# Reordered transposes and products in the opening, and a last layer norm by chunk, on two engines

### Which function is being tuned?

```python
# x: 4 sequences x 2048 tokens x 256; 1024 tokens per core
qkv = x @ qkv_w.T + qkv_b;  q, k, v = split(qkv, 3)      # 16 wide
wei = where(tril, q @ k.T, 0)                            # causal, no softmax
x1 = layernorm(x + tile(wei @ v, 16) @ proj_w.T + proj_b)
shared = sum over 2 experts of gelu(x1 @ up.T) @ down.T  # 128 wide
gate = top 4 of softmax(x1 @ router_w.T), else 0         # 16 experts
routed = sum over 16 experts of (gelu(x1 @ up.T) * gate) @ down.T
return layernorm(x1 + shared + routed)
```

### What does the change do?

In the opening, the residual transposes of tile 1 are spread: chunks 0 and 1 after the first two x1 chunks of tile 0 are transposed, chunk 2 after the other two, chunk 3 where all four stood. The low part of unit 0's up product goes ahead of the transposes of the logits. The product across the state of tile 0 goes ahead of its residual. Chunk 1 of tile 1's down sum goes to another bank, `acc[0]`, and for it TensorE waits until two chunks of tile 0 are summed. At the end all goes by chunk; ScalarE centres and scales chunks 0 and 1, VectorE normalises 2 and 3; the -1/2 power is taken of three columns and then of one; the output is issued as chunks 0 and 1, chunk 2, chunk 3.

```diff
         pre_kv_done, b_kept_done = sem("pre_kv_done"), sem("b_kept_done")
         still, logits_done = sem("still"), sem("logits_done")
         neg_done, centred, x1_by_act = sem("neg_done"), sem("centred"), sem("x1_by_act")
+        neg2_done, centred2, out_by_act = sem("neg2_done"), sem("centred2"), sem("out_by_act")
         rt_hi_done, rt_split = sem("rt_hi_done"), sem("rt_split")
         head_sum_done, quads_done, wst_ps, wst_hi_done, wst_split = (
             sem(n) for n in ("head_sum_done", "quads_done", "wst_ps", "wst_hi_done", "wst_split"))
...
         tokens = [slice(c * P, (c + 1) * P) for c in range(NCH)]
         widths = [slice(h * P, (h + 1) * P) for h in range(KH)]
         PAIRS = ((0, 2), (2, 4))
-        ENDING = ((0, 2), (2, 3), (3, 4))
+        ENDING = ((0, 1), (1, 2), (2, 3), (3, 4))
+        LAST_BY_ACT = (0, 1)
+        CLOSING = ((0, 3), (3, 4))
 
         def wait(eng, s, count):
 
...
         X1_DVE = NCH - len(BY_ACT)
         BY_POOL = ((0, 0), (0, 1), (1, 1), (2, 0), (2, 1))
 
-        sums = [[(acc[0], 0), (acc[0], 1), (acc[1], 0), (acc[1], 1)], [(m0, 0), (m0, 1), (m1, 0), (m2, 0)]]
+        sums = [[(acc[0], 0), (acc[0], 1), (acc[1], 0), (acc[1], 1)], [(m0, 0), (acc[0], 0), (m1, 0), (m2, 0)]]
 
         def summed_up(t, c):
 
...
             for p in range(NT):
                 spread_gates(p)
 
-            for q in range(NT):
-                for a, b in PAIRS if q < NT - 1 else ENDING:
-                    sp.wait_ge(ln2.done, NCH * q + b)
-                    sp.dma_start(out_v[q][:, a:b, :], out_tok[:, a:b, :]).then_inc(out_dma, 16)
-            sp.wait_ge(out_dma, 16 * (len(PAIRS) + len(ENDING)))
+            for a, b in PAIRS:
+                sp.wait_ge(ln2.done, b)
+                sp.dma_start(out_v[0][:, a:b, :], out_tok[:, a:b, :]).then_inc(out_dma, 16)
+            n = len(LAST_BY_ACT)
+            sp.wait_ge(out_by_act, n)
+            sp.dma_start(out_v[NT - 1][:, 0:n, :], out_tok[:, 0:n, :]).then_inc(out_dma, 16)
+            for a, b in ENDING[n:]:
+                sp.wait_ge(ln2.done, NCH + b - n)
+                sp.dma_start(out_v[NT - 1][:, a:b, :], out_tok[:, a:b, :]).then_inc(out_dma, 16)
+            sp.wait_ge(out_dma, 16 * (len(PAIRS) + 1 + len(ENDING) - n))
 
         @block.gpsimd
         def _(pool):
...
             split_low(*BY_POOL[4])
             for a, b in PAIRS:
                 rstd(ln2, 0, a, b)
-            for a, b in ENDING:
+            for a, b in CLOSING:
                 rstd(ln2, NT - 1, a, b)
 
         @block.scalar
...
             tile(1)
             high(NT - 1, NE - 1)
 
+            act.wait_ge(neg2_done, 1)
+            act.wait_ge(out_dma, 16 * len(PAIRS))
+            for c in LAST_BY_ACT:
+                act.activation(out_tok[:, c, :], total(c), ACT.Identity, bias=neg_mean[:, c:c + 1]).then_inc(centred2, 1)
+            act.wait_ge(ln2.rstd_done, NCH + CLOSING[0][1])
+            for c in LAST_BY_ACT:
+                act.wait_ge(centred2, c + 1)
+                act.activation(out_tok[:, c, :], out_tok[:, c, :], ACT.Copy, scale=ln2.rstd[:, c:c + 1]).then_inc(out_by_act, 1)
+
         @block.tensor
         def _(pe):
             def warm(n, ps, of):
...
                 elif u == 0:
 
                     pe.wait_ge(ln1.done, X1_DVE + NCH)
-                if u < NE - 1:
+                if u == 0 and t > 0:
+                    down_chunks(t, u, range(1))
+
+                    pe.wait_ge(summed, 2)
+                    mm = down_chunks(t, u, range(1, NCH))
+                elif u < NE - 1:
                     mm = down_chunks(t, u, range(NCH))
                 else:
                     for a, b in PAIRS:
...
                 lgt_part(0, 0)
                 pe.wait_ge(x1lo_done, KH)
                 lgt_part(0, 1).then_inc(lgt_ps, 1)
-                residual(1, range(NCH))
+                residual(1, (3,))
+                up_part(0, 0, 1).then_inc(up_done, 1)
                 front_logits(0)
                 front_proj(1)
-                up_part(0, 0, 1).then_inc(up_done, 1)
                 up(0, 1)
                 up(0, 2)
                 front_gatet(0)
...
             front_ds(0)
             prefix_state(1)
             proj_stack()
-            residual(0, (0, 1))
             front_across(0)
-            residual(0, (2, 3))
+            residual(0, range(NCH))
             front_qkv(1)
             front_proj(0)
             keep(6, up_ps[1])
             front_tok(1)
             front_scores(1)
             front_x1t(0, (0, 1))
+            residual(1, (0, 1))
             front_ds(1)
             front_x1t(0, (2, 3))
+            residual(1, (2,))
             front_within(1)
             front_across(1)
             opening()
...
                 pe.wait_ge(lo_done, NE * (NT - 1) + u + 1)
                 return down_chunks(NT - 1, u, range(a, b))
 
-            for u in range(NE - LAG, NE - 1):
-                last_down(u, *ENDING[0])
-
-            last_down(NE - LAG, *ENDING[1])
-            last_down(NE - 1, *ENDING[0]).then_inc(acc_done, 1)
-            for u in range(NE - LAG + 1, NE):
-                mm = last_down(u, *ENDING[1])
-            mm.then_inc(acc_done, 1)
-            for u in range(NE - LAG, NE):
-                mm = last_down(u, *ENDING[2])
-            mm.then_inc(acc_done, 1)
+            for c in range(2):
+                for u in range(NE - LAG, NE - 1):
+                    last_down(u, c, c + 1)
+            for c in range(2):
+                last_down(NE - 1, c, c + 1).then_inc(acc_done, 1)
+            for c in range(2, NCH):
+                for u in range(NE - LAG, NE):
+                    mm = last_down(u, c, c + 1)
+                mm.then_inc(acc_done, 1)
 
         @block.vector
         def _(dve):
...
             low(NT - 1, NE - 1)
 
             q = NT - 1
-            for n, (a, b) in enumerate(ENDING):
-                dve.wait_ge(acc_done, 2 + n)
-                back_add(q, a, b)
-                if n > 0:
-                    moments(ln2, q, *ENDING[n - 1])
-                back_stats(q, a, b)
-                if n > 0:
-                    var_eps(ln2, q, *ENDING[n - 1])
-            moments(ln2, q, *ENDING[-1])
-            var_eps(ln2, q, *ENDING[-1])
+
+            def closing_add(c):
+                dve.wait_ge(acc_done, 2 + c)
+                back_add(q, c, c + 1)
+
+            for c in range(2):
+                closing_add(c)
+                back_stats(q, c, c + 1)
+            closing_add(2)
+            moments(ln2, q, *PAIRS[0])
+            back_stats(q, 2, 3)
+            a, b = LAST_BY_ACT[0], LAST_BY_ACT[-1] + 1
+            dve.wait_ge(ln2.moments_done, NCH * q + b)
+            dve.tensor_scalar(neg_mean[:, a:b], ln2.moments[:, a:b, 0], -1.0, None, ALU.mult).then_inc(neg2_done, 1)
+            moments(ln2, q, 2, 3)
+            var_eps(ln2, q, *CLOSING[0])
+            closing_add(3)
+            back_stats(q, 3, 4)
+            moments(ln2, q, 3, 4)
+            var_eps(ln2, q, *CLOSING[1])
 
             dve.wait_ge(out_dma, 16 * len(PAIRS))
-            for a, b in ENDING:
+            for a, b in ENDING[len(LAST_BY_ACT):]:
                 normalise(ln2, q, a, b, total, out_tok)
 
 
```

### What did one profiled run look like?

The page is one execution under the profiler, slowest core; times in us unless marked ns, Lnnn a source line. Parts: engine busy times, 40 slices in busy tenths (PEclk is TensorE's granted clock), DMA queues, the critical chain, the costliest instruction groups (busy, mean ns, idle before and its releaser), DMA issues.

```text
span 137.7 us, 2419 instructions; the slowest of 8 cores (137.0 to 137.7 us)
## 1 busy us (share of the span) xinstructions
PE 129.8 (94%) x918; PEld 113.9 (83%) x918; DVE 82.7 (60%) x203; ACT 69.5 (51%) x123; POOL 18.7 (14%) x29
## 2 busy tenths in 40 slices
PE   6999999999899999999999999999999999999920
PEld 6877776778788999888889998999889998999920
DVE  2025278898966968752955435679554544545491
ACT  4034598989946445639364543353534444353100
POOL 7000035949200000000000000022000000000040
PEclk9999999999999999999999999999999999999998
DMA  5899999500899800180001378951300000000004
GB/s 93 206 297 310 315 335 331 199 5 10 170 134 294 312 8 0 19 290 0 0 0 38 121 271 279 307 217 48 112 0 0 0 0 0 5 2 0 0 0 152
DMA packets 6363, 16.80 MB, mean 122 GB/s; under 512 B 816, under 2 KB 1840, under 8 KB 6352
## 3 DMA queue, kind: packets, MB, share of 16 engines
q1 hardware_dynamic: 6352, 16.65, 40.4%
HBM read 15.53 MB, written 1.11 MB: 121 GB/s over the span
## 4 chain that ended last, share of the span: by engine, by line
PE 84%; DVE 9%; ACT 2%; issue 1%; POOL 1%; DVEq 0%; POOLq 0%
PE up_ps L749 30%; PE acc L767 19%; PE m L767 17%; PE up_ps L560 4%; PE up_ps L566 2%; DVE ln_stats L904 2%; DVE x_tok L925 1%; PE m L712 1%; DVE up_lo L887 1%; PE m L579 1%; DVE pre_ln L1018 1%; POOL ln_rstd L357 1%; PE m L621 1%; ACT x1t_hi L441 1%; DVE out_tok L925 1%
## 5 line engine op out<-in xcount | busy, mean ns | idle before, releaser
L1027 DVE TENSOR_TENSOR h_lo<-h_gelu,h_hi 128x512 fp32r<-128x512 f32 x36 | 24.7, 689 | 19.5 <-ACT h_hi L473 19.3
L473 ACT ACTIVATE h_hi<-h_gelu 128x512 fp32r<-128x512 f32 x36 | 22.7, 630 | 24.6 <-DVE h_gelu L1036 16.6
L462 ACT ACTIVATE h_gelu<-up_ps 128x512 f32<-128x512 f32 x36 | 21.2, 593 | 21.0 <-PE up_ps L749 20.1
L1036 DVE TENSOR_TENSOR h_gelu<-h_gelu,gates 128x512 f32<-128x512 f32 x32 | 22.0, 689 | 14.5 <-ACT h_gelu L462 13.5
L749 PE MATMUL up_ps<-x1t_hi,up_hi 128*128 128x512 f32 x72 | 28.7, 399 | 0.0
L749 PE MATMUL up_ps<-x1t_hi,up_lo 128*128 128x512 f32 x72 | 28.4, 395 | 0.0
L749 PE MATMUL up_ps<-x1t_lo,up_hi 128*128 128x512 f32 x72 | 22.4, 392 | 0.0
L357 POOL TENSOR_TENSOR ln_rstd<-ln_var_eps,mhalf 128x2 f32<-128x2 f32 (+2 forms) x8 | 6.2, 792 | 111.8 <-DVE ln_var_eps L914 111.8
L767 PE MATMUL acc<-dn_hi,h_hi 128*128 128x256 f32 x72 | 20.4, 283 | 0.5 <-DVE x_tok L925 0.5
L767 PE MATMUL m<-dn_hi,h_lo 128*128 128x256 f32 x72 | 20.4, 283 | 0.0
L767 PE MATMUL m<-dn_lo,h_hi 128*128 128x256 f32 x72 | 20.4, 283 | 0.0
(11 more groups left out here) (164 smaller groups left out, 159.8 us busy)
## 6 DMA issues: line engine op xcount, KB each, us to landing
gates<-gate_dram SPq DMA_DIRECT2D x16, 512.0 KB, 9.2
gates<-up_t SPq DMA_DIRECT2D x5, 384.0 KB, 12.4
gates<-down_t SPq DMA_DIRECT2D x5, 384.0 KB, 13.0
x_t<-xt SPq DMA_DIRECT2D x4, 256.0 KB, 6.5
x_tok<-xt_prefix SPq DMA_DIRECT2D x2, 512.0 KB, 6.7
out<-out_tok SPq DMA_DIRECT2D x3, 256.0 KB, 2.6
h_gelu<-up_t SPq DMA_DIRECT2D x1, 384.0 KB, 8.9
h_gelu<-down_t SPq DMA_DIRECT2D x1, 384.0 KB, 9.4
```

Source lines behind the costliest of these rows:

```text
L462: act.activation(h_gelu[:, (NE * t + u) % NHG, :], up_ps[u % NUP][:, :], ACT.Gelu).then_inc(gelu_done, 1)
L473: act.activation(h_hi[:, u % RING, :], h_gelu[:, g % NHG, :], ACT.Copy).then_inc(hi_done, 1)
L1027: dve.tensor_tensor(h_lo[:, u % RING, :], h_gelu[:, (NE * t + u) % NHG, :], h_hi[:, u % RING, :].bitcast(F32), ALU.subtract).then_inc(lo_d ...
L1036: dve.tensor_tensor(held, held, gates[:, r, :], ALU.mult)\
```

### What were the times without the change?

| what | before |
|---|---|
| time, median of 3 runs | 139.5 us (139.14 to 142.8) |
| profiled execution: its own time, its span | 139.39 us, 137.7 us |
| spans of the 8 cores | 137.0 to 137.7 us |
| granted TensorE clock, mean by core | 0.991 to 0.997 |
| busy: TensorE, VectorE, ScalarE, GpSimd | 94%, 60%, 51%, 14% |
| chain that ended last: TensorE, VectorE, ScalarE | 84%, 9%, 2% |
| waits of TensorE above 0.2 us in all | 1.1 us (start), 0.5 us (first down product), 0.3 us (logits) |
| -1/2 power on GpSimd, 128x1, 128x2 (median), 128x4 | 0.55, 0.70, 1.31 us |
| one chunk 128x256: ScalarE centre, scale; VectorE normalise to the output | 0.47, 0.51; 0.41 us |
| output issue, one (median); to landing | 0.39; 2.5 us |

### What did the forecast say?

The prediction took the TensorE queue to bound the kernel nearly everywhere, except the opening (14 to 36 us) and last 8 us, where another engine sets the pace. 139.5 + 0.3 (opening) + 0.1 (ending) = 139.9 us, range 139.0 to 140.7.

### Faster or slower?

Change in run time: +0.87%.

| what | before | changed |
|---|---|---|
| time, median of 20 runs each | 139.67 us (139.13 to 142.8) | 141.01 us (139.74 to 145.91) |
| ratio of undisturbed runs, 95% interval | | 1.0087 [1.0060, 1.0114] |
| profiled execution: its own time, its span | 139.39, 137.7 us | 140.72, 139.0 us |
| spans of the 8 cores | 137.0 to 137.7 us | 137.6 to 139.0 us |
| first down product waits for VectorE | 0.5 us | 0.7 us |

The change made the kernel slower by 0.9%, about 1.2 us. A disturbed run is one that lies 1.5% above the fastest of its own kernel; that cut is at 141.2 us before and at 141.8 us for the changed kernel, so six runs of 141.52 to 141.75 us count for the changed kernel, while 141.48 and 141.86 us are left out before.

A forecast was written before the change was run, and what follows sets the result against it.

The forecast's parts named there:

- no change by 2%: Whole kernel: time stays within 2% of before, chance 0.95; faster by over 2% 0.02, slower by over 2% 0.03.
- I see only about 0.1 us free: 0.42 us less 0.1 us: Opening, behind the transpose of 20.83 us: two residual chunks delay tile 0's last transposes and the whole chain by about 0.3 us.
- TensorE reaches the unit after it some 0.6 us sooner, but this buys nothing: Opening: unit 0's last products fill the wait for the logits, but the first down product still waits for VectorE.
- the product across the state gains nothing: Opening: that product goes sooner, but tile 0's projection stands behind the same queued work, so no gain.
- The ending, forecast at +0.1 us: Last 8 us: ScalarE's output ready at about 134.4 us, so issues start there instead of 134.29 us, 0.1 us later.
- TensorE has the same products and ends at the same time: Ending: the changed order leaves the end of TensorE's products where it was, a shift of zero.
- ScalarE's pair does wait for a power of three columns: Ending: ScalarE, taking two of four normalisations, waits about 1.0 us for one power, estimated between 0.7 and 1.31 us.
- the feared way to slower: Late ScalarE pair holds back all three issues by 1 us, delayed opening weight split adds 2 us: 142.9 us; slower chance 0.03.
- Sum: 139.5 + 0.3 + 0.1: Whole kernel: 139.5 us plus 0.3 us for the opening and 0.1 us for the ending gives 139.9 us.

### Why was the prediction wrong?

The forecast was 139.9 us, 0.4 us above 139.5 us, with a range of 139.0 to 140.7 us; measured were 141.01 against 139.67 us, a ratio of 1.0087 [1.0060, 1.0114], or 1.2 us. The direction was right, and so was "no change by 2%"; the size was not. Of the 1.2 us, 0.42 us is a steady cost that the change makes on every core. The other 0.8 us comes from runs in which single cores were late, and it is not shown that the change makes them so.

**The main cause of the steady part: an early start of a chain was delayed.** ScalarE can round x1 transposed only when TensorE has transposed the last chunks of tile 0. Two residual chunks of tile 1 were put ahead of those transposes. The distance from the last unchanged instruction (TensorE's transposes of the stacked weights, at 13.5 us) to ScalarE's rounding went from 7.97 to 8.39 us, and to the first down product from 21.37 to 21.81 us, on every core within 0.04 us. A kernel with the opening's part of the change alone had 21.79 us, and its cores, those below 138.8 us (called on time here), had spans 0.40 us above the same of the kernel before, so it holds the whole steady cost. With these residual transposes back at their old place the rounding was back at its old distance. The distance to the first down product was then 21.54 us, so not all of the 0.42 us came back; the last paragraph of this section says why.

**The step "I see only about 0.1 us free: 0.42 us less 0.1 us".** Mis-sized: none of it was free. The forecast delay was 0.3 us, the measured one 0.42 us. I had taken the space ahead of the next product for slack: before the change that product starts on core 7 at 21.03 us, 0.20 us behind the transpose of 20.83 us, while transposes in a row start 0.11 us apart. The space did not close. In the changed kernel the first chunk starts 0.11 us behind the same transpose (21.80 less 21.69 us), and the same product starts 0.31 us behind the second chunk (22.33 less 22.02 us), whose two transposes take 0.22 us. The 0.09 us stands ahead of this product in both orders; why, no run shows. The Trainium skill, Perfetto Trace Analysis, section "Tensor Engine Instruction (MATMUL, LD_WEIGHTS)", says that the end of a TensorE instruction in the profile is estimated and not observed; by that, such spaces are read from starts. The trace agrees: single transposes are 0.27 us long and start 0.11 us apart.

**The step "TensorE reaches the unit after it some 0.6 us sooner, but this buys nothing".** Right. Measured against the shifted chain TensorE reached the next unit 0.57 us sooner (28.28 us against 27.58 us, with a chain 1.27 us later), and its wait at the first down product grew from 0.5 to 0.7 us. With unit 0's last products alone moved back to their old place it took 21.80 us from the last unchanged instruction to the first down product, as with the whole change.

**The step "the product across the state gains nothing".** Not tried alone. What is left of the change in the opening, beside the residuals of tile 1 and unit 0's products, added nothing that the traces show.

**The ending, forecast at +0.1 us.** It came out at 0: with the old ending in place of the new one the on-time cores moved by 0.02 us. That it came so near is luck, as two parts of it missed and cancel. The step "TensorE has the same products and ends at the same time" failed: on core 7 the last product starts 96.19 us behind the first down product, against 96.00 us. The new order by chunk comes to the last unit's products 0.36 us sooner, when VectorE has not finished its low part (ready at 130.05 us, product at 130.11 us); before, the product came 0.32 us behind it. With the old ending, and the old bank, it was 96.01 us on core 0, against 96.20 us. Behind the last product the time fell from 6.2 to 6.0 us, where 0.1 us more was forecast. ScalarE's pair does wait for a power of three columns, as forecast (0.85 us where I had estimated 1.0 us), but the first output is issued 2.71 us behind the last product's start, against 2.80 us, so the feared way to slower, issues held back by 1 us, did not come about. Which part of the new tail gave the 0.2 us was not tried alone.

**The step that failed most: "Sum: 139.5 + 0.3 + 0.1".** It treats the median of three runs as the time of cores that run on time, and takes a range of 0.8 us above it. The time is that of the slowest of eight cores, and a core is often 1 to 2 us late. In the runs in which no core of the changed kernel was late its median was 140.01 us (7 of 20), against 139.59 us over the 15 of 20 runs of the kernel before that stayed below 140.5 us: 0.42 us, the same as in the traces. These seven are also its runs below 140.5 us. The other 0.8 us of the measured 1.2 us goes with a difference in how many late runs each series had, a term that the forecast put at nothing. 13 of 20 runs of the changed kernel had a core 1 us or more above the run's median core, and 5 of 20 runs before were above 140.5 us. When the changed kernel ran again beside the kernel before, it was 9 of 12 against 22 of 35, and the ratio 1.0039 [0.9991, 1.0087]. The median of the kernel before was 140.79 us in that series and 139.67 us in the first, so the same kernel moved by 1.1 us from one series to the other.

**Is it the change that makes cores late?** Where it could be traced, no: each of eight late cores had lost 1.1 to 2.6 us at 5 to 15 us, with instructions and orders that both kernels share, and from there to the first down product was as quick as its neighbours. On four of them the same products took 1.10 us in place of 0.65 us; on the other four the granted clock was 0.50, half of the full 2.4 GHz. All eight had just waited 0.4 to 0.7 us for a load, but so had cores that were on time, one of them 1.4 us; what decides is not shown. The Trainium skill, TensorE: Matmul & The Clock Gate, section "Part 1: The HAM clock gate", says that the array runs at 1.2 GHz until activity releases it to 2.4 GHz, and that the point of change differs between runs of one kernel. The trace agrees with the two levels, 0.50 and 1.00. What stays open is the imbalance of the first series, 13 against 5: the repeat did not show it, but counts of this size do not exclude a small effect.

**A theory of mine that fell on the way.** I took the last x1 transposes for the only place where the order feeds the chain, and then, with the logits' transposes, for one of two. With two chunks moved behind the last x1 transposes, and the logits' transposes put first again, the distance from the last unchanged instruction to the first down product (21.37 us before) was 21.59 us and not 21.4 us: the router's product, behind three residual chunks of 0.22 us each, had become 0.2 us late for ScalarE. By that, TensorE had 0.4 to 0.5 us of slack between tile 0's last transposes and the router's product, an estimate from the three chunks' 0.66 us and the 0.2 us. The four residuals at their old place, behind the router's product, used the wait for the logits, which is 0.2 to 0.3 us in the kernel before; with unit 0's last products there too (0.45 us) the logits' transposes came 0.15 us later behind the rounding (4.12 against 3.97 us) and the distance was 0.17 us longer than before.

### What carries over to other kernels?

Work moved into a gap of one engine's queue is free only if nothing behind it in the queue starts a chain on another engine: look for the next instruction that another engine waits for, and do not take a small space in the timeline for slack: here 0.09 us stood ahead of the same product in both orders. A new order can also bring an engine too early to data that another one makes, as at the last unit here, where it cost 0.2 us. When the engine with gained time has to wait for a chain that runs elsewhere, filling its other waits brings nothing. When the metric is the slowest of eight cores, compare cores that start alike over a stretch that begins at the last unchanged instruction; here that showed 0.44 us within 0.04 us, where the ratio from 12 runs had an interval 0.0096 wide, about 1.35 us.

### What did the runs show of the hardware?

- After a wait of 0.4 to 0.7 us for a load in its first 13 us TensorE ran on at a lower rate on eight cores: the same products took 1.6 to 1.7 times as long, or the granted clock was 0.50. Other cores passed a wait of 0.53 us, and one of 1.4 us, at full rate. The slowed cores were 1.1 to 2.6 us late.
- The granted clock in the rows did not always show it: on core 2 of the kernel with the opening's part alone it reads 1.00 from 5.8 to 9.0 us, where products took 1.10 us that take 0.65 us elsewhere. The durations of repeated instructions are the better sign there:

```profile
5.80:9.00 3.20, 3.19 (x20) 2.27 (x20) 0.00 (x0) 0.00 (x0) 0.00 (x0) 1.00 1.06 338
```

- GpSimd's power of three columns took 0.85 us, between 0.70 us for two and 1.31 us for four.
